# The turned tile is evicted between the next step's exponentials

**Trace summary.** How to read it: one execution, slowest core, us unless ns; L and a number is a source line. 1 busy time by engine, 2 the same in 40 slices (tenths; PEclk the granted TensorE clock), 3 DMA queues, 4 the chain that set the end, 5 groups by cost and what they waited for, 6 DMA issues and landing times.

```text
span 767.8 us, 12807 instructions; the slowest of 8 cores (764.3 to 767.8 us)
## 1 busy us (share of the span) xinstructions
PE 718.1 (94%) x4292; PEld 341.4 (44%) x4292; DVE 469.4 (61%) x734; ACT 277.1 (36%) x478; POOL 46.7 (6%) x44
## 2 busy tenths in 40 slices
PE   3489999998998989989999999999999999999996
PEld 1234444445555555434444444444444444444442
DVE  1579999768988887544256644165733265643457
ACT  3346766448788886333100233000233000332000
POOL 1023223120000000000000000000000000000000
PEclk9889999999999999999999999999999999999999
DMA  9699987377789959999311200112200022100021
GB/s 153 116 172 217 186 164 142 69 118 145 172 178 203 239 173 181 230 197 202 96 55 68 90 8 1 55 68 73 79 0 1 1 84 81 56 1 1 15 96 55
DMA packets 62913, 81.46 MB, mean 106 GB/s; under 512 B 36737, under 2 KB 41217, under 8 KB 61826
## 3 DMA queue, kind: packets, MB, share of 16 engines
q1 hardware_dynamic: 52226, 57.58, 26.3%
q0 software_dynamic: 10624, 23.07, 21.7%
HBM read 75.39 MB, written 19.92 MB: 124 GB/s over the span
## 4 chain that ended last, share of the span: by engine, by line
PE 80%; DVE 7%; issue 4%; ACT 4%; DMA 3%; DVEq 0%; ACTq 0%; SPq 0%; POOLq 0%
PE ps L662 29%; PE ps L686 27%; PE ps L511 7%; PE ps L524 6%; PE ps L710 4%; ACT e L1066 3%; DMA wg_sb<-wgT 2%; PE psT L485 2%; DVE cnt L953 1%; PE ps L630 1%; DMA xa<-xin 1%; DVE pvT L904 1%; DVE x L891 1%; PE ps L537 1%; PE ps L540 1%
## 5 line engine op out<-in xcount | busy, mean ns | idle before, releaser
L1072 ACT ACTIVATE frb<-ps 128x512 f32<-128x512 f32 x128 | 76.4, 597 | 314.1 <-PE ps L662 300.2
L876 DVE TENSOR_TENSOR hA<-frb 128x512 bf16<-128x512 f32 x96 | 64.8, 690 | 79.7 <-ACT frb L1072 79.7
L953 DVE SCALAR_TENSOR_TENSOR cnt<-ps,cnt 128x512 bf16<-128x512 f32 x128 | 88.5, 692 | 15.8 <-DVE cnt L948 5.3
L686 PE MATMUL ps<-wpB,hA 128*128 128x512 bf16 x384 | 85.7, 379 | 0.0
L948 DVE TENSOR_SCALAR cnt<-ps 128x512 bf16<-128x512 f32 x32 | 22.0, 687 | 93.9 <-PE ps L686 93.9
L524 PE MATMUL ps<-wg_sb,xnT 128*128 128x512 bf16 x256 | 62.6, 401 | 6.8 <-ACT xnT L993 5.1
L662 PE MATMUL ps<-xT2a,wfcB 128*128 128x512 bf16 x256 | 66.6, 383 | 0.0
L662 PE MATMUL ps<-xT2a,wfcA 128*128 128x512 bf16 x256 | 66.6, 383 | 0.0
L662 PE MATMUL ps<-xT2b,wfcB 128*128 128x512 bf16 x256 | 65.7, 379 | 0.0
L662 PE MATMUL ps<-xT2b,wfcA 128*128 128x512 bf16 x256 | 65.7, 379 | 0.0
L1066 ACT ACTIVATE e<-ps 128x1024 bf16<-128x1024 f32 (+1 forms) x64 | 60.2, 994 | 6.5 <-PE ps L612 6.4
(11 more groups left out here) (97 smaller groups left out, 936.1 us busy)
## 6 DMA issues: line engine op xcount, KB each, us to landing
xa<-xin SPq DMA_DIRECT2D x16, 512.0 KB, 5.1
xr<-xin SPq DMA_DIRECT2D x16, 512.0 KB, 6.6
x2d<-x SPq DMA_DIRECT2D x16, 512.0 KB, 8.8
x2r<-x2d SPq DMA_DIRECT2D x16, 512.0 KB, 3.6
out<-ob SPq DMA_DIRECT2D x32, 256.0 KB, 2.0
wfcA<-wfcT POOLq DMA_DIRECT2D x4, 1024.0 KB, 12.1
wfcB<-wfcT POOLq DMA_DIRECT2D x4, 1024.0 KB, 12.3
xtd<-xt SPq DMA_DIRECT2D x12, 256.0 KB, 9.7
```

What stands on the lines that cost most here:

```text
L686: mm = te.matmul(bank(y0 + nh), hid(f)[:, 128 * tti:128 * tti + 128], wproj(f, nh), start=(f == 0), stop=(f == NF - 1))
L876: ve.tensor_tensor(hid(f), frb[F % 3][:], frb[F % 3][:], ALU.mult).then_inc(s_h, 1)
L953: op = ve.scalar_tensor_tensor(cnt[(n + k) % 2][:], y, TH[k], cnt[(n + k - 1) % 2][:], ALU.is_gt, ALU.add)
L1072: sc.activation(frb[F % 3][:], bank(FB[F % 4]), AF.Relu).then_inc(s_r, 1)
```

**Old kernel.**

- time, median of 3 runs: 769.51 us
- time of the profiled execution: 769.27 us
- its span on the slowest core: 767.8 us
- granted TensorE clock, that core: 0.989
- TensorE busy: 718.1 us (94%)
- VectorE busy: 469.4 us (61%)
- ACT busy: 277.1 us (36%)
- exponentials (L1066), 64: 60.2 us
- evictions of the turned tile (L1104, L1109), 4 + 12: 1.02 us each

**Task.**

```python
g, v = heads(ln(x) @ Wg.T + bg), heads(ln(x) @ Wv.T + bv)
corr = ((g_i . g_j) / (|g_i| |g_j|) * mask + 1) / 2
fit = 1 / ((mean_j(corr) + 0.5) * sum_i(1 / (mean_j(corr) + 0.5)))
attn = softmax(where(mask, corr * fit_i, -1e10))
x = x + (attn @ v) @ Wo.T + bo
h = relu(ln(x) @ W_fc.T) ** 2
y = h @ W_proj.T
out = x + (number of spikes of y in 5 steps) / 5
```

**Patch.** ACT evicted the turned tile at the end of the step in which it was turned, before the two exponentials of the next step. Now, while there are scores, it takes the first exponential of the next step, then evicts, and then takes the second; from the last step with scores on it evicts in the tile's own step as before. TensorE's, VectorE's and the queues' programs are the same.

```diff
+        def out_t(tt):
+            sc.wait_ge(s_t2, tt + 1)
+            if tt < 4:
+                dst = xT2a[:].rearrange("p (c q) -> p c q", c=NC)[:, :, 128 * tt:128 * tt + 128]
+                sc.activation(dst, psT[1][:].rearrange("p (c q) -> p c q", c=NC), AF.Identity
+                              ).then_inc(s_xt2, 1)
+            else:
+                if tt >= 6:
+                    sc.wait_ge(s_xst[tt % 2], 16 * ((tt - 4) // 2))
+                sc.activation(xt2[tt % 2][:], psT[1][:], AF.Identity).then_inc(s_xt2, 1)
+
         for d in range(NB):
             if d < ND:
                 exps(2 * d)
+                if at_step(d, 10) is not None:
+                    out_t(at_step(d, 10))
                 exps(2 * d + 1)
...
-            tt = at_step(d, 9)
-            if tt is not None:
-                sc.wait_ge(s_t2, tt + 1)
...
-                    sc.activation(xt2[tt % 2][:], psT[1][:], AF.Identity).then_inc(s_xt2, 1)
+            if d >= ND - 1 and at_step(d, 9) is not None:
+                out_t(at_step(d, 9))
```

**After the run.** The edit saved 0.67% of the run time.

| | before | after |
|---|---|---|
| time, median of the undisturbed runs | 769.51 us | 764.48 us |
| ratio to before, 95% interval | | 0.9933 [0.9917, 0.9949] |
| span of the profiled execution, slowest core | 767.8 us | 762.9 us |
| first to twelfth turn, mean of the 8 cores | 98.93 us | 94.03 us |

The kernel became faster by 0.67% by the ratio, 5.0 us between the two medians. Some runs are disturbed (the cores of one die show a lower granted clock and take longer); all times here are of undisturbed runs, of which the last experiment had two. The stretch from the first to the twelfth turned tile, the eleven pairs of steps in which the eviction moved, is 4.9 us shorter as a mean of the cores: nearly the whole change of the time lies there.

The account below looks back on a forecast made before the run. TensorE, busy in nearly all of 8.8 us per two steps, idles mainly for pvT, 0.70 us per tile; 0.33 us left gives 3.6 us for 11 tiles, less with scaling, about 3 us: 766.5 us, range 762.5 to 771.

Parts of the forecast that it names:

- The main cause: ACT's queue in steps with scores: second exponential ends at 285.26 instead of 285.81, 0.55 us earlier; pvT and weighing follow.
- The new wait at the bank: Output projection chunk reusing the turned tile's bank: eviction ends 0.37 us later, so TensorE waits until about 284.49.
- of 0.70 us some 0.33 us are left: TensorE, each of 11 moved tiles: 0.33 us of the 0.70 us pvT wait is won, 3.6 us in all.
- in the steps in which VectorE also scales the genes ... I expect less: Steps with gene scaling, VectorE itself nearly full: less won than 0.33 us per tile, making the sum about 3 us.
- The strongest way to the other side: Every tile: new wait of 0.37 us while VectorE's queue holds pvT; 11 x 0.37 adds 4 us, 773.5 us.

Follow-up runs that it names:

- the last experiment: Against the kernel before (769.03 us), only the four tiles whose eviction lies in a step with gene scaling moved; 767.67 and 767.85 us.

**Why the prediction was right, and where it fell short.**

The forecast was 766.5 us, a gain of about 3 us; measured were 764.48 us, a gain of 5.0 us. Direction, place and mechanism were right; the size was too small. A pair of steps, below, is two steps with one turned tile; in eleven of them the eviction moved, and in four of these eleven VectorE also scales genes. The other seven are called ordinary.

**The main cause, as forecast.** ACT no longer stands idle for the turned tile in front of exponentials whose scores are ready. The second exponential ends 0.55 us earlier, measured from the scores of the first, just as worked out from the rows, and the mask, the reciprocal, the residual sum x and the scaled values pvT follow it. TensorE's wait for pvT fell from 7.7 to 2.0 us between 200 and 300 us. That this carries the gain was shown by one more run: with the first exponential and the eviction left where the change put them, and only the second exponential and what follows it in ACT's queue put back by one short activation, the kernel took 769.04 us, the time of before (769.03). Whether the exponential or the reciprocal behind it counts for more was not separated.

**The new wait at the bank, as forecast, but smaller.** The next chunk of the output projection goes into the PSUM bank of the turned tile, and the eviction now ends later. The prediction put 0.37 us on the chunk's wait for it; in an ordinary pair it measured 0.27. The chunk starts 2.24 us behind the scores of the first exponential, exactly as forecast. But TensorE comes to it later than in the rows that the forecast used: the turn now starts 0.15 us behind the end of x, which is 0.26 us behind the start of the last matmuls of the scores, where it was 0.15. The wait is real: with both exponentials ahead of the eviction it grew to 1.24 us, and the kernel took 774.17 us.

**The step that failed: "of 0.70 us some 0.33 us are left", for every tile.** The prediction took the new wait of 0.37 us away from the old one of 0.70, as if all tiles were alike and the waits were spent one after the other. But 0.70 is a mean: TensorE waited 0.54 us for pvT in an ordinary pair and 0.98 us in one with scaling. Nor do the waits subtract: 0.54 less 0.27 would leave 0.27 us, and an ordinary pair won 0.46. The waits lie on two loops that run side by side, and a pair takes the longer of the two. One goes over the exponentials, mask, x and pvT to the weighing: it was the longer one, 8.73 us in an ordinary pair, and 0.55 us off makes 8.18. The other is TensorE's own work, with the first exponential and the eviction ahead of the bank's next use: 8.27 us with its wait of 0.27, as read from the pairs after the change. So the second loop is now the longer one, and 0.46 us are won. With the prediction's own wait of 0.37 the two loops would have given 8.37 us and a gain of 0.36, so that in ordinary pairs its 0.33 missed mainly by the size of the wait, and its mean of 0.70 served by luck. With the wait at the bank removed, by scores put ahead of the chunk, ordinary pairs took 8.17 us as a mean, about where the sum puts the first loop (8.18); as that run also computes the scores earlier, this is a sign and not a proof.

**The step turned the wrong way: "in the steps in which VectorE also scales the genes ... I expect less".** It is more, and it is the larger part of what the forecast missed. There the scaling stands in VectorE's queue between the masks and x, and the first loop is longer still. It stays the longer one after the change, so the new wait hides wholly behind pvT and the whole shift is won: on one core the four took 9.39, 9.63, 9.34 and 9.32 us, which less 0.55 is 8.84, 9.08, 8.79 and 8.77, and 8.80, 8.93, 8.79 and 8.74 were measured. VectorE was indeed nearly full there, busy for 8.16 of the 9.34 us, but it stood idle 0.85 us for the exponential in front of the first mask, which is room for the shift. Why the second of the four won 0.70 us, more than the shift, is open. Seven pairs at 0.46 and four at about 0.6 make 5.7 us on a core that nothing else held, where the forecast had 2.3 and 0.7; stores take part of that back on others, and the mean of the cores is 4.9.

**The strongest way to the other side** (pvT held by VectorE's own queue, so that only the new wait is left) did not come about: VectorE stood idle for the exponentials before the change (13.3 us in front of the masks between 200 and 300 us), and that idle time shrank to 6.7 us.

**What to carry to other kernels.**

On an engine whose queue runs in order, put work that is ready ahead of work that still waits for another engine, and see which consumer of the delayed work has slack: here an eviction moved behind one exponential gained 0.67%, and moved behind two it lost 0.60%. When a change takes time off one wait and adds another, don't subtract the waits; add up each loop of one period and take the longer, before and after, and do it for each kind of period by itself. Where the loop that was shortened is still the longer one, as in the steps with scaling, the new wait costs nothing.

**What the runs showed that was not expected.**

**A store takes part of the gain back.** In the eighth of the eleven pairs of steps, one with scaling, the residual sum x waits on most cores until the store of the residual sum two tiles before (x2d) has landed and freed its buffer; on core 5 it is the eviction that waits, 1.58 us, for the store of an earlier turned tile. VectorE and TensorE of core 4 of the kernel after, by the timeline:

```profile
263.79 0.69 DVE L891 TENSOR_TENSOR x<-ps,xr 128x512 f32<-128x512 f32 x1 [1.28 <-DMA x2d<-x]
264.40 0.68 DVE L904 TENSOR_TENSOR pvT<-ps,rec 128x512 bf16<-128x512 f32 x1
...
265.23 0.30 PE L630 MATMUL ps<-e,R 128*64 128x256 bf16 x2 [1.60 <-DVE pvT L904]
```

Before the change that pair took 9.3 us on seven cores and 9.9 on one; after it 8.7 to 8.8 us on three and 9.3 to 10.5 on five, so that as a mean of the cores it won nothing (9.40 and 9.44 us). The stores of 512 KB landed 5.4 to 14.3 us after their issue on that core, 9.2 as a median, while the core's DMA engines were busy 0.90 of the stretch from 200 to 300 us; shorter pairs leave less time for them. That these pairs are held by stores was read from the waits and not tried by a run. The Trainium skill, "DMA: Bandwidth & Descriptors", section "Anatomy of one DMA — SWDGE (gpsimd) path", fits one DMA issued by GpSimd with 2.0 us plus the bytes at 436 GB/s, by which 512 KB would take an estimated 3.2 us. These stores are issued by SyncE and run beside many other transfers, so that the fit is not made for them; the measured times decide.

**The clock fell after the same idle time on some cores only.** In front of the fifteenth of the 16 turns, behind the steps with scores, TensorE stands idle 2.29 us for x on every core. After it the granted clock fell to 0.50, the lower level of 1.2 GHz, on cores 0, 1 and 6 of the kernel before and on cores 1, 2 and 5 of the kernel after, and not on the others. Stretches of core 0 of the kernel before (stretch and its length in us; busy us of TensorE, its weight loads, VectorE, ACT and GpSimd, each with its instructions; granted clock, DMA share, GB/s), in which the idle time ends at 332.82:

```profile
332.00:334.00 2.00, 1.18 (x12) 0.85 (x13) 1.83 (x4) 0.42 (x1) 0.00 (x0) 0.99 1.06 157
334.00:336.00 2.00, 2.00 (x6) 0.63 (x5) 0.34 (x2) 0.61 (x1) 0.00 (x0) 0.50 1.01 135
336.00:338.00 2.00, 2.00 (x8) 0.82 (x7) 0.69 (x1) 0.60 (x1) 0.00 (x0) 0.66 1.05 176
338.00:340.00 2.00, 2.00 (x11) 0.94 (x10) 0.58 (x1) 0.89 (x3) 0.00 (x0) 1.00 1.05 294
```

From the fifteenth turn to the sixteenth it takes 9.0 us with it and 7.35 without, 1.7 us more. After the change these three cores are the slowest of the run (762.5 to 762.9 us); before it two of the three are (767.6 and 767.8), and the third took 765.6. Three cores are hit before and three after, at the same cost, and so it is no part of the gain; why these cores and not the others is open.
